# Attention over heads plus channel mix: queries stored by slice, mix weights loaded in quarters, residual added one key block earlier

**Profile.** One profiled execution on the slowest core, in us unless ns is written; L12 is line 12 of the kernel. 1 busy time (PEld: TensorE's weight loads), 2 busy tenths in 40 slices (PEclk: granted clock), 3 DMA queues, 4 the chain that ended last, 5 costly groups with the idle time before them and its releaser, 6 DMA issues.

```text
span 1247.6 us, 22035 instructions; the slowest of 8 cores (1219.4 to 1247.6 us)
## 1 busy us (share of the span) xinstructions
PE 1017.1 (82%) x7146; PEld 676.4 (54%) x7214; DVE 877.7 (70%) x821; ACT 881.6 (71%) x1121; POOL 73.3 (6%) x92
## 2 busy tenths in 40 slices
PE   3897788988987988988778888865467776999997
PEld 1353455555555656666546666644356554844443
DVE  5321477555578887788967776785569989878863
ACT  2555677777678988888869888876578894555531
POOL 2002000000000000000000100100000000110110
PEclk9899999999999999999989999998788897999999
DMA  8924248611156468368986897799853424644443
GB/s 274 322 35 68 33 83 148 125 46 46 46 109 135 97 71 116 64 124 115 149 94 69 103 139 99 78 111 160 151 88 75 114 50 124 122 77 99 66 61 62
DMA packets 96896, 129.31 MB, mean 104 GB/s; under 512 B 63664, under 2 KB 82752, under 8 KB 95824
## 3 DMA queue, kind: packets, MB, share of 16 engines
q1 hardware_dynamic: 87344, 81.41, 33.3%
q0 software_dynamic: 9440, 46.46, 25.8%
HBM read 81.63 MB, written 60.92 MB: 114 GB/s over the span
## 4 chain that ended last, share of the span: by engine, by line
PE 50%; ACT 16%; DMA 11%; issue 10%; DVE 10%; SPq 1%; ACTq 0%; DVEq 0%
PE ps L339 12%; ACT eg L659 11%; PE ps L476 10%; PE ps L332 9%; PE ps L414 8%; PE ps L432 8%; DMA qsl<-qd 8%; DMA stage<-wq 2%; DVE eg L998 2%; DVE d L981 2%; DVE d L986 2%; ACT cxo L678 1%; ACT kT L547 1%; PE ps L330 1%; ACT vN L550 1%
## 5 line engine op out<-in xcount | busy, mean ns | idle before, releaser
L659 ACT ACTIVATE eg<-ps 128x912 bf16<-128x912 f32 x576 | 514.6, 931 | 54.7 <-PE ps L414 47.2
L414 PE MATMUL ps<-qsl,kT 128*128 128x228 bf16 x2304 | 326.1, 267 | 124.7 <-ACT eg L659 73.5
L432 PE MATMUL ps<-eg,vN 128*128 128x228 bf16 x2304 | 314.5, 268 | 9.7 <-DVE cxo L1007 5.1
L414 PEld LDWEIGHTS ps<-qsl,kT 128*128 128x128 bf16 x2304 | 203.3, 99 | 219.6 <-issue 186.4
L998 DVE TENSOR_TENSOR eg<-eg,rr 128x3648 bf16<-128x3648 bf16 x144 | 295.4, 2052 | 11.4 <-ACT rr L670 11.3
L981 DVE TENSOR_TENSOR d<-eg 128x1824 bf16<-128x1824 bf16 x144 | 159.1, 1105 | 146.3 <-ACT eg L659 145.9
L432 PEld LDWEIGHTS ps<-eg,vN 128*128 128x128 bf16 x2304 | 230.2, 100 | 20.5 <-issue 11.1
L332 PE MATMUL ps<-wv,xnT 128*128 128x512 bf16 x502 | 122.9, 385 | 19.3 <-ACT eg L659 14.0
L339 PE MATMUL ps<-xnT,wk 128*128 128x512 bf16 x486 | 113.8, 388 | 24.9 <-ACT eg L659 15.3
L339 PEld LDWEIGHTS ps<-xnT,wk 128*128 128x128 bf16 x512 | 49.0, 99 | 83.4 <-issue 31.2
L664 ACT ACTIVATE den<-den 128x912 f32<-128x912 f32 x72 | 69.9, 971 | 27.0 <-DVE den L991 26.7
(11 more groups left out here) (108 smaller groups left out, 742.2 us busy)
## 6 DMA issues: line engine op xcount, KB each, us to landing
out<-cxo POOLq DMA_DIRECT2D x27, 912.0 KB, 9.3
qsl<-qd SPq DMA_DIRECT2D x34, 456.0 KB, 8.1
xt<-x SPq DMA_DIRECT2D x24, 512.0 KB, 5.9
out<-cxo SPq DMA_DIRECT2D x9, 912.0 KB, 9.6
out<-xres POOLq DMA_DIRECT2D x9, 912.0 KB, 23.3
x<-out SPq DMA_DIRECT2D x9, 912.0 KB, 9.9
out<-go POOLq DMA_DIRECT2D x12, 456.0 KB, 7.5
xs<-x SPq DMA_DIRECT2D x8, 512.0 KB, 13.2
```

The source lines that it names most:

```text
L414: r = e.matmul(ps[:, o:o + W], kT[blk % 2][:, g * 1024 + kk * 128:g * 1024 + kk * 128 + 128], qsl[:, (s % 2) * GW + g * W:(s % 2) * GW + ( ...
L432: r = e.matmul(ps[:, o:o + W], vN[blk % 2][:, kk * D + g * 128:kk * D + g * 128 + 128], src[:, (m % 2) * GW + g * W:(m % 2) * GW + (g + 1) ...
L659: e.activation(eg[(n // 2) % RING][:, o:o + 4 * W], psap((u % 2) * 1024, [[512, 2], [1, 2 * W]]), AF.Exp, scale=1.0 / 32.0).then_inc(s_dr, 1)
```

**Starting point.**

| what | value |
|---|---|
| median of three runs | 1256.72 us |
| the profiled execution: its time, its span on the slowest core | 1249.16 us, 1247.6 us |
| spans of the eight cores | 1219.4 to 1247.6 us |
| TensorE (matmul) busy | 1017.1 us, 82% |
| VectorE busy | 877.7 us, 70% |
| ScalarE busy | 881.6 us, 71% |
| SyncE's DMA queue | 87344 packets, 81.41 MB, 33.3% of 16 engines |
| GpSimd's DMA queue | 9440 packets, 46.46 MB, 25.8% of 16 engines |
| chain that ended last: share of the query load | 8% |

**Task.**

```python
def attn(x, Wq, bq, Wk, bk, Wv, bv):          # x (4, 4096, 1024), 8 heads of 128
    q, k, v = heads(x @ Wq + bq), heads(x @ Wk + bk), heads(x @ Wv + bv)
    scores = einsum('bngh,bmgh->bnmg', q, k) / sqrt(1024)
    probs = softmax(scores, axis=-1)          # over the 8 heads g, not over the keys m
    return einsum('bnmg,bmgh->bngh', probs, v)

def ffn(x, W_r, W_k, W_v, mu_r, mu_k):
    x_prev = shift_by_one_position(x)
    xr = mu_r * x + (1 - mu_r) * x_prev
    xk = mu_k * x + (1 - mu_k) * x_prev
    return sigmoid(xr @ W_r) * (square(relu(xk @ W_k)) @ W_v)

x = x + attn(layernorm(x), ...)
x = x + ffn(layernorm(x), ...)
```

**Patch.** The query buffer in memory, `qd`, was laid out head by head: a slice's load read, in each of 128 partitions, eight pieces of 228 elements (456 bytes). It is now laid out slice by slice, so the load reads one piece of 1824 elements per partition. The store of queries, which was one transfer per unit of 512 columns, is now made per pair of units and cut at the slice borders. The two mix weights of 2 MB that were loaded whole at step 224 come in quarters at steps 180 to 192 and 208 to 220. The residual additions move from behind segments 19 to 27 to behind segments 10 to 18.

```diff
+N_WK, N_WR = (180, 184, 188, 192), (208, 212, 216, 220)
...
-    qd = nc.dram_tensor("qd", [128, NH * NQ], BF16)
+    qd = nc.dram_tensor("qd", [128, NSL * GW], BF16)
...
-            if s >= F0:
-                e.wait_ge(d_in, 16 * (s - F0 + 1))
+            if s >= 2 * NSL:
+                e.wait_ge(d_in, 16 * min(NSL, s - 2 * NSL + 1))
             e.dma_start(out_h.ap()[:, sl * GW:(sl + 1) * GW], cxo[:], accum_op=OP.add).then_inc(d_ca, 16)
...
-            if 2 * NSL < s <= 3 * NSL:
-                add_rows(s - 2 * NSL - 1)
+            if NSL < s <= 2 * NSL:
+                add_rows(s - NSL - 1)
...
-        def store_q(c, i):
-            if i % 2 == 0:
-                e.wait_ge(s_qh, 4 * c + i // 2 + 1)
-            else:
-                e.wait_ge(s_dr, use["Q", c, i // 2] + 1)
-            src = qse[i] if c < 2 else qst[8 * (c - 2) + i]
-            e.dma_start(bass.AP(qd, i * NQ + c * 512, [[NH * NQ, 128], [1, 512]]),
-                        src[:]).then_inc(d_qe[i] if c < 2 else d_qt[c - 2], 16)
+        def store_q(c, p):
+            e.wait_ge(s_dr, use["Q", c, p] + 1)
+            src, o = (qse, 2 * p * 512) if c < 2 else (qst, (8 * (c - 2) + 2 * p) * 512)
+            for sl in range(512 * c // W, (512 * c + 511) // W + 1):
+                lo, hi = max(sl * W, 512 * c), min(sl * W + W, 512 * c + 512)
+                e.dma_start(bass.AP(qd, sl * GW + 2 * p * W + lo - sl * W, [[NSL * GW, 128], [W, 2], [1, hi - lo]]),
+                            ap(src, o + lo - 512 * c, [[512, 2], [1, hi - lo]])
+                            ).then_inc(d_qe[p] if c < 2 else d_qt[c - 2], 16)
...
-            e.dma_start(qsl[:, (s % 2) * GW:(s % 2) * GW + GW], bass.AP(qd, sl * W, [[NH * NQ, 128], [NQ, 8], [1, W]])
-                        ).then_inc(d_ql[s % 2], 16)
+            e.dma_start(qsl[:, (s % 2) * GW:(s % 2) * GW + GW], qd.ap()[:, sl * GW:(sl + 1) * GW]).then_inc(d_ql[s % 2], 16)
...
-        def load_wf(wi, dst):
+        def load_wf(wi, dst, r4, count=1):
             e.wait_ge(d_wf[wi], 64)
-            e.dma_start(ap(dst, 0, [[D, 8], [1, D]]),
-                        wfd[wi].ap().rearrange("(cj p) d -> p cj d", p=128)).then_inc(d_fl[wi], 16)
+            e.dma_start(ap(dst, 2 * r4 * D, [[D, 2 * count], [1, D]]),
+                        wfd[wi].ap()[r4 * 256:(r4 + count) * 256, :].rearrange("(cj p) d -> p cj d", p=128)
+                        ).then_inc(d_fl[wi], 16)
...
-            if n == 224:
-                load_wf(0, wkT)
-                load_wf(1, wrT)
+            if n in N_WK:
+                e.wait_ge(s_fill, use["K", 7, 3] + 1)
+                load_wf(0, wkT, N_WK.index(n))
+            if n in N_WR:
+                e.wait_ge(s_fill, last_of_chunk[7] + 1)
+                load_wf(1, wrT, N_WR.index(n))
```

More of the change, by code:

```diff
@@ L142, in build_nc @@
     xt = [at("xt%d" % i, D, F32, XT0 + 4096 * i) for i in range(2)]
-    qst = [at("qst%d" % i, 512, BF16, KV0 + 32768 + 1024 * i) for i in range(16)]
+    qst = at("qst", 16 * 512, BF16, KV0 + 32768)
     bvz = at("bvz", D, BF16, BVZ0)
@@ L158, in build_nc @@
         (EG0, EG0 + 16384, KV0 + 32768, KV0 + 16384, EG0, EG0 + 16384))]
-    qse = [at("qse%d" % i, 512, BF16, EG0 + 32768 + 1024 * i) for i in range(8)]
+    qse = at("qse", 8 * 512, BF16, EG0 + 32768)
     bvhi = at("bvhi", D, BF16, EG0 + 40960)
@@ L201, in build_nc @@
     d_tr = [sem("d_tr%d" % i) for i in range(2)]
-    d_qe = [sem("d_qe%d" % i) for i in range(8)]
+    d_qe = [sem("d_qe%d" % i) for i in range(4)]
     d_qt = [sem("d_qt%d" % i) for i in range(2)]
@@ L481, in k_u @@
             if c == 0 and d == 0:
-                e.wait_ge(d_fl[0], 16)
+                e.wait_ge(d_fl[0], 64)
             e.wait_ge(s_mk, c + 1)
@@ L488, in r_u @@
             if c == 0 and d == 0:
-                e.wait_ge(d_fl[1], 16)
+                e.wait_ge(d_fl[1], 64)
             e.wait_ge(s_mr, c + 1)
@@ L543, in unit_evict @@
                 if c == 2 and i == 0:
-                    e.wait_ge(d_qt[0], 128)
-                    e.wait_ge(d_qt[1], 128)
+                    e.wait_ge(d_qt[0], 192)
+                    e.wait_ge(d_qt[1], 192)
                 h, o = (c // 2) % 2, i * 1024 + (c % 2) * 512
@@ L552, in unit_evict @@
                 if c == 1:
-                    e.wait_ge(d_qe[i], 16)
+                    e.wait_ge(d_qe[i // 2], 48)
                     e.wait_ge(s_qc, i + 1)
-                return e.activation(qse[i][:], bank(b), AF.Identity, bias=cvec[:, i:i + 1])
-            return e.activation(qst[8 * (c - 2) + i][:], bank(b), AF.Identity, bias=cvec[:, i:i + 1])
+                return e.activation(qse[:, i * 512:(i + 1) * 512], bank(b), AF.Identity, bias=cvec[:, i:i + 1])
+            o = (8 * (c - 2) + i) * 512
+            return e.activation(qst[:, o:o + 512], bank(b), AF.Identity, bias=cvec[:, i:i + 1])
         def pair_evict(kind, c, p):
@@ L653, in exps @@
                 elif n == 8:
-                    for i in range(8):
-                        e.wait_ge(d_qe[i], 32)
+                    for p in range(4):
+                        e.wait_ge(d_qe[p], 96)
                     e.wait_ge(s_bz, 4)
@@ L831, in copy_query @@
                 e.wait_ge(s_dr, use["Q", 0, i // 2] + 1)
-            e.tensor_copy(ap(qsl, i * W, [[GW, 2], [1, W]]), ap(qse[i], 0, [[W, 2], [1, W]])).then_inc(s_qc, 1)
+            e.tensor_copy(ap(qsl, i * W, [[GW, 2], [1, W]]), ap(qse, i * 512, [[W, 2], [1, W]])).then_inc(s_qc, 1)
         for i in range(4):
@@ L1120, in pool_program @@
         with nc.allow_non_contiguous_dma(reason="eight bytes a head, once"):
-            e.dma_start(bass.AP(qd, 2048, [[NH * NQ, 128], [NQ, 8], [1, 4]]),
+            e.dma_start(bass.AP(qd, (NSL - 1) * GW + W - 4, [[NSL * GW, 128], [W, 8], [1, 4]]),
                         ap(qsm, 0, [[4, 8], [1, 4]])).then_inc(d_qm, 16)
@@ L1199, in load_q @@
                 if c < 2:
-                    for i in range(8):
-                        e.wait_ge(d_qe[i], 16 * (c + 1))
+                    for p in range(4):
+                        e.wait_ge(d_qe[p], 48 * (c + 1))
                 else:
                     for k in range(c - 1):
-                        e.wait_ge(d_qt[k], 128)
+                        e.wait_ge(d_qt[k], 192)
                 if s == NSL - 1:
@@ L1256, in sp_program @@
         for c in range(2):
-            for i in range(8):
-                store_q(c, i)
-                if c == 1 and i == 1:
+            for p in range(4):
+                store_q(c, p)
+                if c == 1 and p == 0:
                     load_x(10)
@@ L1271, in sp_program @@
             if n in after and after[n][0] == "Q":
-                for i in (0, 1):
-                    store_q(after[n][1], 2 * after[n][2] + i)
+                store_q(after[n][1], after[n][2])
             s = n // KPB
@@ L1287, in sp_program @@
         e.wait_ge(s_fill, use["S", NIT - 1, 1] + 1)
-        load_wf(2, wvT)
+        load_wf(2, wvT, 0, 4)
         for c in range(2, NCH):
```

**Outcome.** Slower: a run takes 3.8% more time than it did.

The change makes the kernel slower: 1299.45 us median (1295.53 to 1308.52, four runs) against 1252.93 us beside it, a ratio of 1.0377 with a 95% interval of 1.0302 to 1.0452. Medians in this document are over all executions; the ratios leave disturbed ones out, so where the two differ the ratio decides.

The account below looks back on a forecast made before the run. TensorE and ScalarE together pace the attention loop, with DMA the limit around the turn from third to fourth key block. Query waits give 31 us, the second block takes back about 4: 27 to 28 us gained, 1229 us, between 1214 and 1249.

Parts of the forecast that it names:

- TensorE's waits for queries would go: At the turn from third to fourth key block: query waits go almost wholly, giving 31 us.
- the query stores become more numerous and smaller: In the first block, where nothing is near its limit for long; no cost in us was put on them.
- about 4 us in the second block: Loss in the second block, which takes the residual: DMA share 0.67 there, staying near 0.8 after the change.
- its way to the other side: Second block: residual meets weight casts, x loads, transposes; context evacuations wait; nine segments at 4 to 5 us each; 1265 us.

**Why the prediction was wrong.**

It forecast 1229 us, faster by 27 us, and the kernel became 3.8% slower (1299.45 against 1252.93 us; ratio 1.0302 to 1.0452). The main cause is two new stalls, each on its own larger than the gain: with the residual put back to its old place, which leaves the first stall alone, the kernel took 1.0062 of its time before (1.0029 to 1.0095), and with the old query layout put back, which leaves the second alone, 1.0171 (1.0089 to 1.0254). Query stores in pieces of 112 to 456 bytes fill the DMA engines in the first block, and the residual additions fill them at the end of the second, where they hold up the transposes and x loads for the third.

- **The gain was right in place, and its size nearly so.** The prediction said that TensorE's waits for queries would go and give 31 us, at the turn from the third key block to the fourth. On the slowest core the segments of the turn, 27 to 29, went from 91.4 to 57.9 us, and TensorE no longer waits for queries. That 33.5 us stand so near to 31 is in part chance: three waits at the turn made 24.6 of the 31.2 us and the fourth, of 6.6 us, stood at 632 us, and in the mean of the eight cores the segments went from 83.3 to 56.5 us. What the prediction had not said is that the parts share this gain: the weights in quarters alone gave 0.7% (ratio 0.9927), where the small loads met the residual and the slow query load earlier; with the cheap query load or with the residual moved as well, the stretch took 57 us.

- **The step that failed first: "the query stores become more numerous and smaller; they fall in the first block, where nothing is near its limit for long".** That sentence put the stores at nothing. They cost 45 us on the slowest core (36.3 us in segments 3 and 4, 8.6 us ahead of the first segment); with the old layout put back, stores and loads, the whole kernel was 26 us faster. The kernel before, with its stores cut into the same short pieces and nothing else changed but their release per pair, took 1.0779 of its time; with the same release and three transfers per pair, but in 1024-byte pieces, it took 0.9968. So the number of transfers and the later release are free, and the length of the pieces is the cause. The store's packets took 140 us of all 16 engines in place of 30, and from 60 to 320 us the share of SyncE's queue rose from 37.9 to 83.5%. The layout gave the loads pieces of 3648 bytes and so cut their packet time from 157 to 67 us, but it paid for that with the stores: the sum of both rose from 187 to 206 us, and the stores' part fell where keys were waiting for it.

- **Why it reached the path.** SyncE's queue keeps its order. Query loads that wait for slow stores held the queue for 39.8 us in all (9.4 before). The stores behind them then went out together, and the chain waited 27.96 us for the last, since the eviction of new keys needs its place.

- **The step that failed second: the residual would cost "about 4 us in the second block", since the DMA share is 0.67 there and would come to 0.8.** With the residual alone put back, the ratio fell from 1.0377 to 1.0062: it cost 39 us. The share came out near the forecast, 0.74 for the block, but a mean over 230 us is the wrong measure. The prediction had read the stretch from 370 to 600 us (0.67) and the one from 640 to 810 us (0.79), and passed over the 40 us between them, the start of the third block. There the DMA engines were full before anything was moved:

```profile
600.00:640.00 40.00, 28.26 (x208) 20.41 (x210) 31.59 (x29) 29.03 (x37) 2.80 (x4) 0.91 1.02 134
```

  Contexts, weight casts, x loads and transposes coincide there. The moved additions run two segments behind the ones that issue them, so those behind segments 14 to 16 went out at 609, 636 and 663 us, where the third block begins in the kernel after. With the residual on top the share was 1.02 for 95 us, from 605 to 700 us, the issue of two transposes took 25.3 us, and ScalarE waited 33.0 us for the rows of x behind them. The prediction did name this crowd as its way to the other side, at 1265 us, but looked for the damage in the evacuations of the context. These waited in the first block alone (once, 15.3 us, at 273 us); the damage came through the transposes and x loads, which SyncE's queue issues in order.

- **Whether the two stalls add to each other is not shown.** With the layout put back and the residual left in place, segments 16 to 19 took 151.6 us on the slowest core, against 132.8 with the whole change and 102.0 before. But in the mean of the eight cores they took 125.5, 124.6 and 97.8 us: the residual costs some 27 us there with either layout, and two cores far above the others make the difference on the slowest.

**What to carry to other kernels.**

A layout that makes loads long can make stores short, or the other way round: cost both directions, in packets and in the stretch where they run, before calling one of them cheap. Before work is moved into a stretch, read the DMA share of its fullest part and what the in-order queue issues there, not the mean of the stretch, and leave no gap between the stretches that are read. And a wait in an in-order queue delays all that stands behind it, so ask of a transfer that becomes slower whether the same queue waits for it, and what stands behind that wait.

**What the runs showed of the hardware that was not expected.**

- Pieces of 456 bytes cost much more when stored than when loaded. From 60 to 320 us in the kernel before, a loaded packet of 456 bytes took 60 ns in the mean; the stored ones of that size took 197 ns in the kernel after, more than the 117 ns of a stored 1024-byte packet. Full engines alone do not explain it: from 810 to 910 us, where the share was 0.93, a loaded packet of 456 bytes took 95 ns in the mean. The medians are low (26 ns loaded, 29 ns stored, 46 ns for the stored 1024 bytes), so the mean is a tail of long packets; what they wait for is not shown. The Trainium skill, "DMA: Bandwidth & Descriptors", section Specifications, gives 512 bytes as the least transfer for line rate and says that the engine reads, modifies and writes below it. By that rule the stores here would be slow, and the trace agrees: with 1024-byte pieces the stores' packets took 30 us of all 16 engines, with the short ones 140 us. For the loads the price is smaller: 67 us in 3648-byte pieces, 157 us in pieces of 456 bytes.
- The same short pieces made the kernel 98 us longer (7.8%) at the old places and, as one part of the change, cost some 45 us at the new ones, where two heads of a slice lie side by side. No run separates the places from the load that goes with them.
- On a full set of engines the issue of a transfer holds the issuing queue itself. A DMA transpose took 1.25 us to issue in the clear and 23.42 us at the worst in the kernel after. It is not the transpose alone: in the kernel before, at the turn to the fourth block, the issue of one query load behind the two weight loads of 2 MB took 29.48 us, most of the 39.75 us that it needed to land, against 0.5 us in the clear.

```profile
838.81 6.72 SPq L1235 DMA_DIRECT2D wkTs<-wfd  x1
845.62 14.91 SPq L1235 DMA_DIRECT2D wrTs<-wfd  x1
869.24 29.48 SPq L1209 DMA_DIRECT2D qsl<-qd  x1
```
